# Nine groups of cells beside each scatter round, and two more rounds in the sort

## What was changed

A scatter round of the sweep stands beside nine groups in place of eight, and the loops of all engines are unrolled over 18 groups in place of 16. The ring of exponentials has nine slots. Fourteen rounds in place of twelve stand in the sort: two are ranked at the start of its last merge, and packed at its turns 20 and 21. The packing and the attribute loads in a round go from every second to every third group. SyncE reads the addresses of a round in two parts.

```diff
-CELL_ROUND = 8
+CELL_ROUND = 9
 CELL_UNROLL = 2 * CELL_ROUND
-NC = NBLK // NSC * RANK_PARTS
-RANK_BESIDE = (1, 5, *range(8, 18))
-EARLY = len(RANK_BESIDE)
+NC = 378
+ROUNDS_BESIDE = (*range(1, 20, 2), 20, 21)
+RANKS_BESIDE = {1: 1, 5: 1, **{m: sum(min(max(t // 2, 0), 10) == m - 8 for t in ROUNDS_BESIDE) for m in range(8, 19)}}
+EARLY = sum(RANKS_BESIDE.values())
 FIRST_PACK = 9
 CELL_ROUNDS = NBLK // NSC - EARLY
...
 EXPO_RING = CELL_ROUND
+HALF_ROUND = -(-CELL_ROUND // 2)
...
             loop(1, rounds // 2, True)
-            for t in range(rounds // 2 * U, (rounds // 2 + 1) * U):
+            assert rounds % 2 == 0 and (rounds + 1) * CELL_ROUND <= NC
+            for t in range(rounds // 2 * U, NC + 3):
                 peeled(t, True)
-            assert rounds % 2 == 0 and rounds // 2 + 1 == NC // U - 1
-            for t in range((NC // U - 1) * U, NC + 3):
-                peeled(t, False)
...
-                if turn == 0 or (turn % 2 == 1 and r < EARLY - 1):
+                if turn == 0 or (turn in ROUNDS_BESIDE and r < EARLY - 1):
                     r += 1
                     for j in range(NSC):
                         load_attr(r, j)
...
-                at_blocks = nc.values_load_multi_w_load_instructions(
-                    code_blocks[0:1, ds(r * (CELL_ROUND * G), groups * G)], engines=[mybir.EngineType.SP], min_val=0,
...
+                def read_blocks(c0):
+                    n = min(HALF_ROUND, groups - c0)
+                    return nc.values_load_multi_w_load_instructions(
+                        code_blocks[0:1, ds(r * (CELL_ROUND * G) + c0 * G, n * G)], engines=[mybir.EngineType.SP], min_val=0,
...
                 for c in range(groups):
-                    load_expo(Group(r * CELL_ROUND + c, c, 0), c, at_blocks[c * G:(c + 1) * G])
-                    if attr and c in (1, 3, 5):
-                        q, j = r + EARLY - 1, c // 2
+                    k = c % HALF_ROUND
+                    if k == 0:
+                        at_blocks = read_blocks(c)
+                    load_expo(Group(r * CELL_ROUND + c, c, 0), c, at_blocks[k * G:(k + 1) * G])
+                    if attr and c in (1, 4, 7):
+                        q, j = r + EARLY - 1, c // 3
                         sp.wait_ge(s_pack, q * NSC + (j + 1 - NSC))
...
-                if turn == 0 or (turn % 2 == 1 and r < EARLY):
+                if turn == 0 or turn in ROUNDS_BESIDE:
                     for j in range(NSC):
                         pack(r, j)
...
-                if c in (1, 3, 5) and not (isinstance(r, int) and (r == 0 or r > CELL_ROUNDS)):
-                    pack(r + EARLY - 1, c // 2)
-                if c in (2, 4, 6) and not (isinstance(r, int) and r >= CELL_ROUNDS):
-                    load_attr(r + EARLY, c // 2 - 1)
+                if c in (1, 4, 7) and not (isinstance(r, int) and (r == 0 or r > CELL_ROUNDS)):
+                    pack(r + EARLY - 1, c // 3)
+                if c in (2, 5, 8) and not (isinstance(r, int) and r >= CELL_ROUNDS):
+                    load_attr(r + EARLY, c // 3)
...
-                    if m in RANK_BESIDE:
+                    for _ in range(RANKS_BESIDE.get(m, 0)):
                         rank_early(r)
                         r += 1
```

More of the change, by code:

```diff
@@ L654, in cell_round @@
             def cell_round(r, attr, last, groups=CELL_ROUND):
-                at_blocks = nc.values_load_multi_w_load_instructions(
-                    code_blocks[0:1, ds(r * (CELL_ROUND * G), groups * G)], engines=[mybir.EngineType.SP], min_val=0,
-                    max_val=(NT * NT - 1) * P * P * 4,
-                    skip_runtime_bounds_check_because="the codes are clamped to the last block when they are written")[1]
-                for c in range(groups):
-                    load_expo(Group(r * CELL_ROUND + c, c, 0), c, at_blocks[c * G:(c + 1) * G])
-                    if attr and c in (1, 3, 5):
-                        q, j = r + EARLY - 1, c // 2
+                def read_blocks(c0):
+                    n = min(HALF_ROUND, groups - c0)
+                    return nc.values_load_multi_w_load_instructions(
+                        code_blocks[0:1, ds(r * (CELL_ROUND * G) + c0 * G, n * G)], engines=[mybir.EngineType.SP], min_val=0,
+                        max_val=(NT * NT - 1) * P * P * 4,
+                        skip_runtime_bounds_check_because="the codes are clamped to the last block when they are written")[1]
+                for c in range(groups):
+                    k = c % HALF_ROUND
[4 more added lines that the diff above has]
+                        q, j = r + EARLY - 1, c // 3
                         sp.wait_ge(s_pack, q * NSC + (j + 1 - NSC))
```

## The program it belongs to

```python
def _L0_gnn_ref(H, row, col, num_nodes):
    norm = jnp.sqrt(jnp.sum(H * H, axis=1, keepdims=True))
    Hn = H / jnp.maximum(norm, EPS)
    scores = jnp.sum(Hn[row] * Hn[col], axis=1)
    m = jax.ops.segment_max(scores, row, num_segments=num_nodes)
    e = jnp.exp(scores - m[row])
    s = jax.ops.segment_sum(e, row, num_segments=num_nodes)
    attn = e / s[row]
    return jax.ops.segment_sum(attn[:, None] * H[col], row, num_segments=num_nodes)
...
edge_index = jnp.stack([src, dst])
x = _layernorm(x + _L0_gnn_ref(x, src, dst, 3125), axis=-1)
x = _layernorm(x + _L1_gnn_ref(x, edge_index, edge_attr_32, ...), axis=-1)   # message network and GRU
x = _layernorm(x + _L2_gnn_ref(x, L2_gnn_W, edge_weight, src, dst, edge_type_8), axis=-1)   # weights by relation
x = _layernorm(x + _L3_gnn_ref(x, edge_index, edge_weight1, ...), axis=-1)   # two attention convolutions
```

## The kernel as it stood

| part of the profiled execution | value |
|---|---|
| its own time | 6203.27 us |
| its span | 6201.5 us |
| PE, DVE, ACT, POOL busy over the span | 70%, 68%, 42%, 67% |
| granted TensorE clock from 580 to 1600 us | 0.50 |
| vector operations of one rank round, mean ns | 970, 812, 590, 581, 565, 203, 190, 149 |
| last slices of the cell sweep: PE busy, 1520 to 1540 and 1540 to 1560 us | 20.00 and 9.75 us |
| scatters in 1480 to 1500 and 1500 to 1520 us | 7 and 0 |

### One profiled run, no edit

How to read it: one execution, slowest core, us unless ns; L and a number is a source line. 1 busy time by engine, 2 the same in 40 slices (tenths; PEclk the granted TensorE clock), 3 DMA queues, 4 the chain that set the end, 5 groups by cost and what they waited for, 6 DMA issues and landing times.

```text
span 6201.5 us, 153414 instructions
## 1 busy us (share of the span) xinstructions
PE 4357.8 (70%) x34827; PEld 3735.9 (60%) x34828; DVE 4197.5 (68%) x13075; ACT 2589.0 (42%) x8398; POOL 4184.4 (67%) x4299
## 2 busy tenths in 40 slices
PE   2544898889666666663333335888888888888887
PEld 2222888889556555543333334777777677777776
DVE  7998777777666666634434445777777767777776
ACT  0322787878333333331111112444444434444443
POOL 0553677774577777727777775777777757777774
PEclk9776555555555556555555555555555555555555
DMA  3433455544222222221111112111111311111113
GB/s 127 117 101 102 129 139 129 130 130 117 36 41 41 40 41 40 40 53 26 26 26 26 26 26 26 26 26 26 26 26 26 25 23 26 26 26 26 26 26 22
DMA packets 595918, 328.88 MB, mean 53 GB/s; under 512 B 222328, under 2 KB 529585, under 8 KB 595820
## 3 DMA queue, kind: packets, MB, share of 16 engines
q0 software_dynamic: 137024, 129.39, 12.2%
q1 hardware_dynamic: 442668, 188.07, 11.7%
q10 hardware_dynamic: 16128, 10.24, 0.6%
HBM read 245.12 MB, written 82.18 MB: 53 GB/s over the span
## 4 chain that ended last, share of the span: by engine, by line
PE 26%; POOL 26%; issue 22%; DVE 12%; DMA 8%; SPq 3%; ACT 1%; DVEq 1%; POOLq 0%; ACTq 0%
POOL xg L575 26%; PE PS L904 8%; DMA xg<-conv_nodes,gidx 7%; PE PS L793 5%; PE PS L784 3%; SPq L651 3%; DVE qT_all L1532 2%; DVE qT_all L1533 2%; PE PS L896 2%; PE PS L774 1%; PE PS L816 1%; PE PS L1007 1%; PE PS L802 1%; DMA xg<-relation_nodes,gidx 1%; DVE big L1497 1%
## 5 line engine op out<-in xcount | busy, mean ns | idle before, releaser
L575 POOL DMA_INDIRECT xg<-conv_nodes,gidx x1808 | 1709.2, 945 | 651.6 <-issue 463.6
L552 POOL DMA_INDIRECT edges_by_destination<-row,slot_i x810 | 874.0, 1079 | 608.6 <-ACT slot_i L1073 385.0
L575 POOL DMA_INDIRECT xg<-relation_nodes,gidx x832 | 785.0, 944 | 349.7 <-issue 246.5
L575 POOL DMA_INDIRECT xg<-source_part,gidx x832 | 808.7, 972 | 292.5 <-issue 252.6
L1837 DVE TENSOR_TENSOR OUT<-OUT,PS 128x65 f32 (+1 forms) x1664 | 369.8, 222 | 769.7 <-PE PS L1007 548.3
L793 PE MATMUL PS<-xg,sort_b 128*128 128x66 f32 x3616 | 879.3, 425 | 3.6 <-DVE sort_b L1919 3.6
L1007 PE MATMUL PS<-xg,sort_b 128*128 128x64 f32 x1664 | 408.5, 427 | 642.2 <-DMA xg<-relation_nodes,gidx 362.2
L793 PEld LDWEIGHTS PS<-xg,sort_b 128*128 128x128 f32 x3616 | 812.9, 330 | 43.6 <-issue 31.1
L1007 PEld LDWEIGHTS PS<-xg,sort_b 128*128 128x128 f32 x1664 | 370.4, 328 | 680.9 <-issue 638.0
L904 PE MATMUL PS<-qT_all,xg 128*128 x3024 | 729.4, 423 | 30.0 <-DVE xg L1747 25.5
L904 PEld LDWEIGHTS PS<-qT_all,xg 128*128 128x128 f32 x3024 | 688.4, 333 | 47.5 <-issue 47.1
(11 more groups left out here) (348 smaller groups left out, 8778.4 us busy)
## 6 DMA issues: line engine op xcount, KB each, us to landing
big<-edges_by_source SPq DMA_DIRECT2D x1512, 64.0 KB
edges_by_source<-sort_a SPq DMA_DIRECT2D x125, 320.0 KB, 2.9
xg<-conv_nodes,gidx POOLq DMA_INDIRECT x1808
edges_by_destination<-feat SPq DMA_DIRECT2D x1, 15688.0 KB, 44.6
rows<-edges_by_destination SPq DMA_DIRECT2D x208, 74.0 KB
xg<-source_part,gidx POOLq DMA_INDIRECT x832
xg<-relation_nodes,gidx POOLq DMA_INDIRECT x832
edges_by_destination<-row,slot_i POOLq DMA_INDIRECT x810
```

Of the source, the lines that this page charges most:

```text
L552: pool.indirect_dma_start(out=t_edge1[:, :], in_=row1[:, j, c * RF:(c + 1) * RF], in_offset=None, out_offset=bass.IndirectOffsetOnAxis(ap= ...
L575: pool.indirect_dma_start(out=xg[:, g.ring, j, cols], out_offset=None, in_=table[:, :], in_offset=bass.IndirectOffsetOnAxis(ap=gidx[:, g.r ...
```

## A guess before measuring

GpSimd's scatters bound the sweep before, SyncE's load queue after: 933 to 882 us gains 51 us, two rank rounds give back 9 us, net about 42 to 45 us, so 6158 us, range 6130 to 6198 us.

## Measured

The edit saved 0.56% of the run time.

The changed kernel takes 6171.4 us (median of five runs, 6166.33 to 6172.42), the kernel before 6202.84 us beside it: a ratio of 0.9944, with a 95% interval from 0.9929 to 0.9958. It is faster by 31 us.

The account below looks back on a forecast made before the run.

Parts of the forecast that it names:

- The old limit: Cell sweep before: GpSimd's 15 scatters, 20.4 us a round, set the pace; eight groups need 16.8 us, nine 18.9 us.
- The new limit: Cell sweep after: SyncE's queue loading exponentials becomes the limit, 2.32 us a group, 20.9 us for nine.
- Its estimate for GpSimd as the limit: Cell sweep after, GpSimd still limiting: 40 rounds of 20.4 us and 18 groups, 854 us, a gain of 79 us.
- The size of a round: Cell sweep after: 21.0 us a round of nine groups, 840 us in rounds, 882 us with 18 x 2.32.
- The rank rounds: Start of the sort's last merge, VectorE's chain: two added rounds at 4.4 us each give back 9 us.
- The way to lose: Cell sweep: SyncE waits for packing every three groups, 23 us a round, sweep 962 us, kernel 6240 us; chance slower 0.09.
- The sum: Whole kernel: sweep gain of 51 us, 9 us given back in the sort, net about 42 to 45 us.
- That last term: Sweep before, groups outside the rounds: 36 groups of 2.11 us, beside 42 rounds of 20.4 us, 933 us in all.

Follow-up runs that it names:

- A second profile of the kernel with the pause: The changed kernel with 96 no-ops ahead of ScalarE's loop, of which the trace shows no record: 6167.47 us, a ratio of 0.9939.

## Looking back

### Why the prediction was right, and where it was off

The kernel took 6171.4 us where 6158 us were forecast, within the range of 6130 to 6198 us. The old limit and the new one were foreseen; the size of the new round was not, and part of the nearness of the number is luck (see the sum).

**The old limit: right.** The forecast said that GpSimd's 15 scatters, 20.4 us a round, set the pace of the sweep and left TensorE idle for 3.6 us of it, so a ninth group would fit. The changed kernel does nine groups in 21.6 us where the old one did eight in 20.4 us, that is 2.40 against 2.55 us a group, and its sweep is 30.4 us shorter (914.2 against 944.6 us). That is the main cause of the gain of 31 us. Moving the two rounds into the sort and leaving eight groups beside each of the rest gave a ratio of 0.9997 (0.9987 to 1.0006).

**The new limit: right.** It said that GpSimd would not stay the limit, because SyncE's queue could not issue 36 loads a round in 20.4 us. VectorE's wait for loads rose from 29.1 to 122.6 us in 650 us, and the chain went over from TensorE to SyncE (51.3% for the loads, 8.1% for the address reads). With the address reads taken out of the rounds the kernel took 6118.83 us, a ratio of 0.9858, with 20.4 us a round and a sweep of 851.4 us. So the queue costs the changed kernel some 56 to 63 us of sweep (907 to 914 us in two profiles), of which the forecast had put down 28 us. Its estimate for GpSimd as the limit was 854 us of sweep, and with the reads out 851.4 us were measured.

**The size of a round: off.** This is the step that failed: 21.0 us a round, taken from SyncE's 2.32 us a group in a stretch behind the last scatter round. The round took 21.6 us, and from the first scatter to the end of the last the 40 rounds took 868 us (from the trace's records), 28 us more than the 840 us forecast. Two things were left out. First, ScalarE's loop over 18 groups came to lie so that its code was loaded anew in each pass: a pause of 2.77 us after its branch, once in two rounds. Moved by 96 instructions it lost the pause, a round took 21.2 us and the sweep 898.8 us. A second profile of the kernel with the pause had 21.4 us a round, so the pause goes with 0.2 to 0.4 us. In the whole time this does not stand out (a ratio of 0.9927, 0.9908 to 0.9947, where the change has 0.9944). Second, that stretch has no packing to wait for, and it has one address read of 1.88 us in a round of eight groups, which is 2.11 us for nine; the change has three such waits and two reads of 2.19 us together. So the reads stand for 0.1 us of the other 0.2 us, and the rest is by argument and not by a run of its own.

On the pause, the page "Runtime: NRT & Kernel Launch" of the Trainium skill, section "Instruction fetch mechanics", says that the instruction memory of most engines holds two blocks of 256 instructions and that a taken branch to a target outside that window makes the engine wait for a fetch. The trace agrees in kind: 297 instructions paused for 2.77 us in one place and 0.21 us in another, and 77 code packets in 650 us became 2.

**The rank rounds: right.** The two rank rounds added at the start of the last merge were forecast to cost 9 us on VectorE's chain; the same instruction of the last merge starts 9.9 us later, and the sweep too. The packing and scattering of these rounds added no more.

**The way to lose: did not happen.** SyncE waiting for the packing every three groups would have made 23 us a round, a price with no row behind it. SyncE shows no wait for packing between 700 and 1350 us, where it had 19 waits of 29.0 us before: it is late, not held.

**The sum: near, in part by luck.** A net gain of 42 to 45 us was forecast, 51 us of it from the sweep; 30.4 - 9.9 = 20.5 us lie in the two traces up to the sweep's end. Besides the 28 us of the rounds, the groups outside them took 4 us more than forecast in the changed kernel (46 us), and 10 us more in the kernel before (86 in place of 76 us). That last term held a slip: 378 groups less 42 x 8 leave 42 outside the rounds, and the sum took 36. With 42 the sweep before comes to 945 us (944.6 measured), and the forecast for the kernel to some 6145 us, 13 us further from the measured time. The second piece of luck is the tail: the profiled execution after has 4643 us behind the sweep, while the kernel before and five variants have 4654 to 4671 us. No line there was changed. Of the 10.7 us, some 7 us go with a higher granted clock (0.78 against 0.64) in a stretch of 90 us, and 7.6 us with shorter gathers (832 indirect reads on GpSimd, 963 against 972 ns each); 4 us came back. That stretch took 106 us at a clock of 0.61 with the two rounds moved and eight groups kept, and 94 us at 0.64 in one variant with nine groups, so it does not follow the change. The cause of the shorter gathers is open.

### What to carry to other kernels

When a round of work is paced by one engine, fill it until the next engine is full, and price that next engine by all that its queue does in a round (issues, address reads, waits), not by its rate in a quiet stretch. A queue that shows no wait may be full: here SyncE's had none in 650 us and held the kernel up, though TensorE's busy share had risen. Count a sweep's groups so that they add up before the sum is used. After a longer unrolling, look at each engine's first instruction behind the loop's branch: here a pause there, with packets on the instruction queue, went away with 96 instructions ahead of the loop.

### What the runs showed of the hardware that was not expected

- The same loop of 297 instructions on ScalarE paused 2.77 us behind its branch in one place and 0.21 us when 96 instructions stood ahead of it. The instruction queue moved packets of 8192 bytes, 77 in 650 us against 2.
- SyncE's issues of loads were longer with ScalarE's pause, though SyncE had no wait: 36 of them took 13.8 and 13.6 us in the two profiles of the changed kernel, and 13.4 us both with the loop moved and with the loop shortened (from the traces' records). Whether the code packets or the pause itself stretches them was not tried.
- The time of an address read went with the number of addresses: 1.21 us for 20 and 0.98 us for 16 on average, against 1.88 us for 32 (from the traces' records). Two reads in place of one cost hardly more for the same addresses.
